# Adapter products on the pair's own two adapters, and the next pair's queries and masks issued first

**Trace summary.** The page is one execution under the profiler, slowest core; times in us unless marked ns, Lnnn a source line. Parts: engine busy times, 40 slices in busy tenths (PEclk is TensorE's granted clock), DMA queues, the critical chain, the costliest instruction groups (busy, mean ns, idle before and its releaser), DMA issues.

```text
span 1100.0 us, 24023 instructions
## 1 busy us (share of the span) xinstructions
PE 1031.8 (94%) x6438; PEld 699.2 (64%) x6438; DVE 658.4 (60%) x1928; ACT 534.8 (49%) x1337; POOL 535.1 (49%) x597
## 2 busy tenths in 40 slices
PE   8999999999459999999999999999999999999998
PEld 6767777677336666666666666666666666666665
DVE  5889897567435555555555555555555555555552
ACT  4457776575344444444444444444444454444441
POOL 3555455257565455545544545555455545554400
PEclk9999999999689999999999999999999999999999
DMA  4433533454366666666666666666666666666631
GB/s 134 134 132 119 172 123 125 145 192 162 105 184 201 215 207 200 191 216 189 185 215 199 207 198 206 197 193 184 219 200 205 192 212 192 187 195 215 204 127 53
DMA packets 95337, 196.16 MB, mean 178 GB/s; under 512 B 31346, under 2 KB 40114, under 8 KB 87110
## 3 DMA queue, kind: packets, MB, share of 16 engines
q1 hardware_dynamic: 63942, 149.49, 41.7%
q0 software_dynamic: 30784, 44.16, 14.7%
q10 hardware_dynamic: 576, 2.10, 0.5%
HBM read 195.08 MB, written 33.56 MB: 208 GB/s over the span
## 4 chain that ended last, share of the span: by engine, by line
PE 64%; ACT 3%; issue 3%; DMA 2%; POOL 1%; ACTq 0%; DVE 0%; SPq 0%; POOLq 0%; DVEq 0%
PE bank L93 23%; PE bank L1477 10%; PE bank L1452 9%; PE bank L1431 9%; PE bank L1439 7%; PE bank L1418 4%; ACT PT L1231 2%; PE bank L1408 2%; DMA QB<-qt_scratch 2%; ACT KT L1231 1%; POOL KV L1132 0%; DMA KV<-in_pool,idxs 0%; POOL KVE L1142 0%; ACTq L76 0%; PE bank L1498 0%
## 5 line engine op out<-in xcount | busy, mean ns | idle before, releaser
L1231 ACT ACTIVATE PT<-bank 112x384 f32<-112x384 f32 x256 | 111.8, 489 | 263.2 <-PE bank L1439 263.0
L1309 DVE CUSTOM_DVE_ANT_0 SM<-bank,FM 128x336 f32<-128x336 f32 x256 | 129.8, 507 | 171.4 <-PE bank L1431 147.6
L1132 POOL DMA_INDIRECT KV<-in_pool,idxs x96 | 95.4, 993 | 116.5 <-PE bank L1452 94.9
L1132 POOL DMA_INDIRECT KVE<-in_pool,idxs_e x90 | 90.6, 1007 | 121.0 <-PE bank L1452 101.1
L1240 ACT ACTIVATE PR<-SM,nb 128x336 f32<-128x336 f32 x256 | 145.9, 577 | 1.7 <-DVE nb L1313 1.5
L1142 POOL DMA_INDIRECT KV<-kv_scratch,idxs x96 | 96.3, 1004 | 62.6 <-DMA KV<-in_pool,idxs 35.7
L1431 PE MATMUL bank<-KT,QB 64*128 64x336 f32 x512 | 108.9, 503 | 16.0 <-DMA QB<-qt_scratch 10.3
L1477 PE MATMUL bank<-W,XT 128*64 128x512 f32 x512 | 123.7, 604 | 0.0
L1142 POOL DMA_INDIRECT KVE<-kv_scratch,idxs_e x93 | 92.7, 997 | 62.7 <-DMA KVE<-in_pool,idxs_e 32.4
L1231 ACT ACTIVATE KT<-bank 128x336 f32<-128x336 f32 x128 | 57.5, 450 | 132.1 <-PE bank L1418 130.1
L93 PE MATMUL bank<-wqh,XTH 128*128 128x512 f32 x256 | 105.8, 413 | 9.6 <-DVE XTL L500 6.5
(11 more groups left out here) (195 smaller groups left out, 2175.0 us busy)
## 6 DMA issues: line engine op xcount, KB each, us to landing
W<-in_w SPq DMA_DIRECT2D x64, 1024.0 KB, 5.8
FM<-mask SPq DMA_DIRECT2D x64, 168.0 KB, 3.9
X<-in_x SPq DMA_DIRECT2D x32, 256.0 KB, 2.8
x_scratch<-X SPq DMA_DIRECT2D x32, 256.0 KB, 2.0
qt_scratch<-QT SPq DMA_DIRECT2D x32, 256.0 KB, 2.9
QB<-qt_scratch SPq DMA_DIRECT2D x32, 256.0 KB, 2.9
XB<-x_scratch SPq DMA_DIRECT2D x32, 256.0 KB
BB<-in_b SPq DMA_DIRECT2D x64, 128.0 KB
```

The lines of the kernel that those rows point to most:

```text
L1132: pool.indirect_dma_start(out=KV[k][:, c, :], out_offset=None, in_=t["pool"], in_offset=bass.IndirectOffsetOnAxis(ap=idxs[k][:, c:c + 1], ...
L1231: return nc.scalar.activation(dst, src, ACT.Copy)
L1309: v.tensor_tensor_reduce(out=SM[u % 2][:, :], in0=bank[u % 2][:, 0:SPAN], in1=FM[k][:, :], scale=1.0, scalar=-3e38, op0=ALU.add, op1=ALU.m ...
```

**Starting point.**

| what | value |
|---|---|
| time, median of 3 runs | 1100.94 us (1097.38 to 1102.38) |
| the profiled execution, own time | 1101.85 us |
| its span | 1100.0 us |
| TensorE busy (products) | 1031.8 us, 94% |
| VectorE / ScalarE / GpSimd busy | 658.4 / 534.8 / 535.1 us |
| granted TensorE clock, mean | 0.984 |
| DMA packets, bytes | 95337, 196.16 MB |

**Reference program.**

```python
x = x + L0(x, cond, weights)            # per-sequence 64x64 mixing matrix
x = x + L1(x, ...)                      # paged window attention, 8 heads, 4 groups, window 256
x = x + (einsum('bsi,bio->bso', x, W[id]) + b[id][:, None, :])   # one of 16 experts per sequence
# L3: dense layer plus one of 8 low-rank adapters (rank 16) per sequence
H  = jnp.einsum('btd,od->bto', x, W)
xa = jnp.einsum('btd,brd->btr', x, A[adapter_idx])
delta = jnp.einsum('btr,bor->bto', xa, Bm[adapter_idx])
x = x + H + delta * scalings[adapter_idx][:, None, None]
```

**Patch.** A is laid out with its 512 inputs on 128 partitions and kept split, high and low side by side; B is multiplied by the scalings ahead, split and stored to DRAM scratch. For each pair SyncE copies the A parts of its two adapters within on-chip memory (2 transfers) and loads their B rows (8 transfers). The first adapter step is 8 products onto 64 rows: high and low of both adapters; a mask keeps each row's own. The second is one product over 128 stacked rows (high, low and their repeats). SyncE's order in the loop changes too.

```diff
+                    def adapters(q):
+                        numbers = [sp.value_load(aid[0:1, bass.ds(q * 2 + b, 1)], min_val=0, max_val=NA - 1)
+                                   for b in range(2)]
+                        wait(sp, s_xa, q)
+                        for b, e in enumerate(numbers):
+                            sp.dma_start(AG[:, :, b, :].bitcast(F32),
+                                         AS[:, :, :, :].rearrange("p (e k) h r -> p e (k h) r", e=NA)[:, bass.ds(e, 1)]
+                                         .bitcast(F32)).then_inc(s_ag, 16)
+                        wait(sp, s_l3, q)
+                        for s in range(4):
+                            for b, e in enumerate(numbers):
+                                row = 32 * s + RANK * b
+                                sp.dma_start(BG[row:row + RANK, :].bitcast(F32), bs_d[s // 3, bass.ds(e, 1)]
+                                             ).then_inc(s_bg, 16)
+
                     if isinstance(p, int) and p == 0:
                         sp.wait_ge(s_new[1], 16 * NCH)
+                    if isinstance(p, int) and p == 0:
+                        sp.wait_ge(s_qto, 16 * PAIRS)
+                    if attention and not last_pair(pr):
+                        queries(pr.move(1))
+                        windows(pr.move(1))
                     if attention:
                         weights(0)
                     if adapted:
                         store(p - 2)
+                    if dense:
+                        if isinstance(p, int) and p == 1:
+                            sp.wait_ge(s_bso, 32)
+                        adapters(p - 1)
...
                     sp.dma_start(XB1[:, :], x1_d[bass.ds(p, 1)]).then_inc(s_x1in, 16)
-                    if isinstance(p, int) and p == 0:
-                        sp.wait_ge(s_qto, 16 * PAIRS)
-                    if not last_pair(pr):
-                        queries(pr.move(1))
-                        windows(pr.move(1))
                     bias_rows()
                     weights(1)
...
-                        v.tensor_tensor(XAM[:, :, :], bank[1 if last_dense(p) else 7][:, 0:P].rearrange("p (b t) -> p b t", b=2),
-                                        adapt[:, bass.ds(r * 2, 2)].unsqueeze(2).to_broadcast([P, 2, T]),
+                        two = 2 * RANK
+                        wait(dve, s_l3, r)
+                        v.tensor_tensor(XAM[:, :], bank[1 if last_dense(p) else 7][0:2 * two, 0:P], amask[:, :],
                                         ALU.mult).then_inc(s_xam, 1)
-                        xam = XAM[:, :, :].rearrange("p b t -> p (b t)")
                         dve.wait_ge(s_xam, at(r, 1, 0))
-                        v.tensor_copy(XAH[:, :], xam).then_inc(s_xah, 1)
+                        v.tensor_copy(XA[0:2 * two, :], XAM[:, :]).then_inc(s_xah, 1)
+                        v.tensor_copy(XA[3 * two:4 * two, :], XAM[0:two, :])
                         dve.wait_ge(s_xah, at(r, 1, 0))
-                        low(XAL[:, :], xam, XAH[:, :]).then_inc(s_xal, 1)
+                        low(XA[2 * two:3 * two, :], XAM[0:two, :], XA[0:two, :]).then_inc(s_xal, 1)
...
                 def adapter(r, of):
                     pe.wait_ge(s_xt3, at(r, 1, 0))
-                    exact_products(mm, bank[of][:, 0:P], [(a_h[:, k, :], a_l[:, k, :], *x3t[k]) for k in range(KC)],
-                                   True, True).then_inc(s_xa, 1)
+                    pe.wait_ge(s_ag, at(r, 32, 31))
+                    for k in range(KC):
+                        high_low = AG[:, 2 * k:2 * k + 2, :, :].rearrange("p h b r -> p (h b r)")
+                        for i, part in enumerate(x3t[k]):
+                            last = mm(bank[of][0:4 * RANK, 0:P], high_low, part, start=k == 0 and i == 0,
+                                      stop=k == KC - 1 and i == 1)
+                    last.then_inc(s_xa, 1)
 
                 def adapted_sum(r, of):
                     pe.wait_ge(s_xal, at(r, 1, 0))
-                    exact_products(mm, bank[of][:, :], [(XAH[:, :], XAL[:, :], b_h[:, 0, :], b_l[:, 0, :])],
-                                   False, True).then_inc(s_l3, 1)
+                    pe.wait_ge(s_bg, at(r, 128, 127))
+                    mm(bank[of][:, :], XA[:, :], BG[:, :], start=False, stop=True).then_inc(s_l3, 1)
```

More of the change, by code:

```diff
@@ L113, in build @@
         tabw_d = nc.dram_tensor("tabw_scratch", [NB, WSLOTS], F32).ap()
+        bs_d = nc.dram_tensor("bs_scratch", [2, NA, RANK, D], F32).ap()
         x_v = t["x"].rearrange("(n p) f -> n p f", p=P)
@@ L129, in build @@
         eid = sb("eid", [1, NB], I32)
-        adapt = sb("adapt", [P, NB])
+        aid = sb("aid", [1, NB], I32)
+        amask = sb("amask", [2 * 2 * RANK, P])
         KVE = sb("KVE", [CH, 2 * NCH * KVW])
@@ L134, in build @@
         QT = sb("QT", [P, 2, KC, T])
-        NWL = KC * D * 2 + KC * P + D
+        NWL = KC * D * 2
+        NWR = NWL + KC * P + D
         wlh = sb("wlh", [P, NWL], F32R)
         wll = sb("wll", [P, NWL], F32R)
+        AS = sb("AS", [P, NA * KC, 2, RANK], F32R)
+        BSH = sb("BSH", [P, D], F32R)
+        BSL = sb("BSL", [P, D], F32R)
         def late(tile, which):
-            a, n = {"wo": (0, D), "w3": (KC * D, D), "a": (2 * KC * D, P), "b": (2 * KC * D + KC * P, D)}[which]
-            k = 1 if which == "b" else KC
-            return tile[:, a:a + k * n].rearrange("p (k n) -> p k n", k=k)
+            a = {"wo": 0, "w3": KC * D}[which]
+            return tile[:, a:a + KC * D].rearrange("p (k n) -> p k n", k=KC)
         s_const = sem("const_ready")
@@ L170, in build @@
         s_wl = sem("late_split")
+        s_bsc = sem("b_scaled")
         s_xth = sem("x1t_high")
@@ L206, in sa @@
                 return pa.enter_context(nc.sbuf_tensor(name, shape, dt))
-            wlr = sa("wlr", [P, NWL])
+            wlr = sa("wlr", [P, NWR])
+            a_raw = wlr[:, NWL:NWL + KC * P]
+            b_raw = wlr[:, NWL + KC * P:NWR]
             wqkv = wlr[:, 0:KC * 1024].rearrange("p (k n) -> p k n", k=KC)
@@ L284, in build @@
             trb = wlr[0:NB, 2 * NW:2 * NW + NB * SLOTS].rearrange("p (b s) -> p b s", s=SLOTS)
[L285 to L289, removed]
+            pni = sa("pni", [NB, 1], I32)
+            pns = sa("pns", [NB, 1], I32)
+            pnf = sa("pnf", [NB, 1])
             scal = sa("scal", [P, 1])
-            N_SMALL = 6
+            N_SMALL = 5
             block = pa.enter_context(nc.Block())
@@ L478, in indices @@
                     yield
-                    step(v.tensor_scalar(pns[:, :], pni[:, :], 4, None, ALU.arith_shift_right))
+                    step(v.tensor_scalar(pns[:, :], pni[:, :], 4, 1, ALU.arith_shift_right, ALU.bitwise_and))
                     yield
@@ L483, in indices @@
                     yield
-                    step(v.tensor_copy(adf[:, :], adi[:, :]))
+                    step(v.tensor_scalar(amask[:, T:P], f257[:, 0:T], 0.0, pnf[:, 0:1], ALU.mult, ALU.add))
                     yield
-                    step(v.tensor_scalar(adapt[:, :], adf[:, :], pnf[:, 0:1], scal[:, 0:1], ALU.is_equal, ALU.mult))
+                    step(v.tensor_scalar(amask[:, 0:T], amask[:, T:P], -1.0, 1.0, ALU.mult, ALU.add))
                     yield
@@ L626, in late_low, with scale_b, adapter_low @@
                     return run
+                def scale_b():
+                    dve.wait_ge(s_wlate, 16 * 6)
+                    v.tensor_scalar(b_raw, b_raw, scal[:, 0:1], None, ALU.mult).then_inc(s_bsc, 1)
+                def adapter_low():
+                    dve.wait_ge(s_wlh, 5)
+                    split(AS[:, :, 0, :], AS[:, :, 1, :], a_raw.rearrange("p (e r) -> p e r", r=RANK))
+                    split(BSH[:, :], BSL[:, :], b_raw).then_inc(s_wl, 1)
                 between = {p: go_on(1, rest) for p in (0, 1, 2, 4)}
@@ L635, in _ @@
                 between.update({21: go_on(1), 23: go_on(2), 26: go_on(4)})
-                between.update({27: late_low(0), 28: late_low(1), 29: late_low(2),
-                                31: in_turn(late_low(3), late_low(4))})
+                between.update({27: late_low(0), 28: in_turn(scale_b, late_low(1)), 29: late_low(2),
+                                31: in_turn(late_low(3), adapter_low)})
                 bodies(dve, body, between)
@@ L665, in _ @@
                     (kri[:, :], t["kv"].rearrange("(o b) -> o b", o=1)),
-                    (adi[:, :], t["ad"].partition_broadcast(P)),
                     (scal[:, :], t["scal"]),
@@ L670, in _ @@
                 sp.dma_start(eid[:, :], t["id"].rearrange("(o b) -> o b", o=1)).then_inc(s_wlate, 16)
+                sp.dma_start(aid[:, :], t["ad"].rearrange("(o b) -> o b", o=1)).then_inc(s_wlate, 16)
                 blocks(1)
@@ L727, in _ @@
                     24: late_weights((late(wlr, "w3"), t["w3T"].rearrange("(k p) n -> p k n", p=P))),
-                    25: late_weights((late(wlr, "a"), t["aT"].rearrange("(k p) n -> p k n", p=P)),
```

(25 more changed lines are left out.)

**Forecast.** The prediction took TensorE to bound the kernel from about 320 us on. It summed 1101 - 36 (products) - 6 (wait for queries) + 5 (waits for new transfers) = 1064 us, range 1048 to 1100.

**Outcome.** The edit hardly moved the run time (-0.34%).

The changed kernel takes 1096.26 us (median of 20 runs, 1091.06 to 1101.26) against 1100.41 us before (20 runs); the ratio is 0.9966, 95% interval 0.9952 to 0.998. Some 42 us were taken out of TensorE's products and about 4 us of it are left. The profiled execution took 1101.26 us, its span is 1099.4 us; it was the slowest of the 20, so the two profiled executions lie only 0.6 us apart (spans of 1100.0 and 1099.4 us).

The account below looks back on a forecast made before the run.

Parts of the forecast that it names:

- TensorE bounds the loop: Loop over pairs from about 320 us: TensorE busy for 194.55 of 200 us, other engines with slack; a pair takes 24.36 us.
- the sum for the products: TensorE's adapter products per pair: 0.5 to 0.8 plus 0.46 us saved, so 1.0 to 1.2 us, 32 to 40 over 32 pairs.
- The mask and split chain: On VectorE in each pair: one copy more, but it ends over 2 us before its reader, so it stays hidden.
- The second pair's wait of 8.75 us for its queries: TensorE at 320.71 us: queries issued ahead of the expert weights land in time, counted as 6 us gained.
- The new transfers have most of a pair to land: Adapter transfers in each pair: DMA engines close to full, yet time to land; 5 us of waits counted for the kernel.
- A load near 23 us a pair: DMA engines: 15.6 us of a pair rises by 5 to 9 us if a 64 B piece costs 30 to 60 ns.
- the rival that had them full at 1180 us: DMA engines: 84 ns per 64 B piece adds 11.6 us, 27 us a pair; slower by over 0.5% had chance 0.16.

**Why the forecast of 1064 us was wrong.**

The forecast said: TensorE bounds the kernel, its products get 1.0 to 1.2 us shorter per pair, a late transfer of queries gives 6 us more, and the new transfers cost 5 us of waits. Measured were 1096.3 us, about 4 us less than before, where 37 were forecast.

**The main cause** is SyncE's issue time together with GpSimd's gathers of old keys and values. SyncE got ten more transfers to issue per pair. The eight loads of B rows alone mostly hold it for 5.9 to 7.6 us of a pair of some 24 us, because they are issued right behind A copies of 64 B pieces: 0.81 us each, while with no A copies ahead they take 0.47. SyncE then issues expert weights, queries and masks at the moment when GpSimd issues its gathers; these land in 7.0 us instead of 3.4 to 4.0, the next weights wait for them, and GpSimd, which used to wait 196 us for TensorE, waits 276 us for gathers. Each of these gives the kernel all or most of its gain back: leaving out the B loads (1060.7 us), leaving out the A copies (1059.2 us), loading half of the expert weights (1061.1 us), A copies in pieces of 256 B (1071.9 us, of which some 15 us are a slower read of the stationary side). Two controls say that it is the issues and not their bytes: with the B loads cut to 1/32 of their bytes the kernel took 1095.1 us, and with no A copies but the same B bytes in sixteen issues instead of eight it took 1083.9 us instead of 1059.2, with the gathers late again at 6.3 to 7.1 us.

Point by point:

- *TensorE bounds the loop; the sum for the products is 32 to 40 us.* Right for the kernel before, and the sum slightly low; in the changed kernel TensorE no longer bounds the loop. The eight products take 0.53 us for 1.39, and the one product 0.33 for 0.79: 1.32 us a pair, 42 us. It agrees with the pair's time without A copies, 23.02 us where it was 24.36. The mask and split chain stayed hidden, as forecast: TensorE never waited for it.
- *The second pair's wait of 8.75 us for its queries goes and gives 6 us.* The wait went, most of the gain did not: the second pair's first product on its queries started at 319.7 us instead of 320.7. The first pair's first product came 1.7 us later than before (292.6 us for 290.9), and from 290 to 320 us TensorE was granted 0.50 of its clock (1.2 GHz) where it had 0.73 on average before, so that the work up to the second pair's queries took 27.2 us where it took 21.1 without the wait. And the step missed what the new order is for. With SyncE's queries and masks put back into the old order and all new transfers kept, the kernel takes 1190.4 us: the queries then stand behind the adapters' issues and TensorE waits 95.6 us for them.
- *The new transfers have most of a pair to land; 5 us of waits.* This is the step that failed. In place of 5 us of waits, TensorE waited 19.6 us for A copies and 14.8 us for keys. Besides, its granted clock was 0.97, 0.97 and 0.99 in the stretches from 320, 640 and 840 us, where it had been 0.99, 1.00 and 1.00: 18 us of full clock lost (0.03 x 320 + 0.03 x 200 + 0.01 x 230) for 3 before. Where the stretches were read closely, the loss is a short fall behind such waits: after waits of 1.11 and 1.90 us at 468 and 471 us the granted clock was 0.61 in the 3 us from 470 us and 0.50 in the next 3. The error was to ask only whether the new transfers arrive in time, in DMA engine time. SyncE's time for ten issues was not in the sum, nor was what the later order does to transfers that were there before.
- *A load near 23 us a pair if a small piece costs 30 to 60 ns.* Too high. The 64,480 packets that go away with the A copies held the 16 engines for 807 us (51.2% of 16 x 1099.4 less 48.6% of 16 x 1054.4), an estimate of 12.5 ns each. It is rough: with the same packets in SyncE's old order their time was 45.9% of 16 x 1186.6 us, which gives 8 ns. The engines' load was 0.79 of 24.4 us, 19.3 us a pair. They were never full on average, and the rival that had them full at 1180 us did not happen; the time was lost in the order of transfers, not in their sum.

A rough account of the two profiled executions: 42 us of products and 10 us of waits for queries gone, and 9 us less waiting for ScalarE's copies (16.6 to 7.8); 34 us of new waits, 15 us of clock in the loop, and 8 us at its start (6 of clock, 2 of the later beginning) came in. That leaves 4 us. The two spans differ by 0.6 us and the medians by 4; the clock is known to 0.01, so each sum here may be off by some us, and the agreement with the medians is no proof.

What stays open is how the 37 us (1059.2 to 1096.3) divide between SyncE's issue time and the shared DMA engines. Raising the issue time alone cost 25 us; no run relieved the DMA engines with the issue time held fixed, since the B issues got quicker too when the expert weights were halved (0.60 us each for 0.81). Nor did a run issue the adapter transfers from another engine than SyncE.

**What to carry to other kernels.**

An engine that issues transfers is a resource with its own time per pair: add up its issues, at the time that the timeline shows for each, before adding ten of them, and look at which transfers they push on top of which others. Where one queue's issues wait for another queue's landing (here the weights are held until gathers are in), a delay there can travel round the loop, and a kernel with 37 us in hand can lose nearly all of it with its DMA engines at 0.79 of their time. Making a copy of fewer, longer pieces brought 24 us here, and the stationary side's stride, some 15 us, had to be paid for in that choice. Merging issues, or a layout with long pieces and no stride, was not tried.

**What the runs showed of the hardware.**

- An issue on SyncE is held up by a copy of many small pieces ahead of it. Behind the A copies of 64 B pieces (1024 each) the first B load took 3.5 us in the pair at 662 us, and one B load up to 4.2 us, where the median issue is 0.37 us; the eight together mostly took 5.9 to 7.6 us, for 3.7 us without A copies and for 3.8 to 4.1 us behind copies of 256 B pieces. With the B loads left out, the load of x that came next was the one held, 2.9 us (median) for 0.37. The number of bytes of the held issue plays no part (7.0 us for eight loads with 64 B a row, at 654 us, and as long with 2 KB a row, at 662 us).
- The DMA engines themselves spent only some 8 to 12.5 ns (the estimates above) on a 64 B piece of a copy within on-chip memory. The Trainium skill (DMA: Bandwidth & Descriptors, section "Why small descriptors are slow (HBM only)") says that copies within on-chip memory are spared the penalty that small descriptors have in HBM; per byte the runs do not bear this out: the same bytes in pieces of 256 B took SyncE's queue 8451 us of engine time (49.4% of 16 x 1069.2) where the 64 B pieces took 9006 (51.2% of 16 x 1099.4), or 8714 in SyncE's old order.
- Reading the 64 columns of the stationary side with a stride of 16 bytes took 217 ns a load for 135, and the products started 0.12 us apart for 0.06. The Trainium skill (SBUF — State Buffer, section "Door 1: The DMA port swizzle (why `[64,N]` ≈ `[32,N]`)") has lines of 16 bytes, with full bandwidth only where consecutive accesses fall in the same line; a stride of four float32 values puts every access in a new line, and the measured factor of 1.6 agrees with that. The same paragraph puts how far one can stride for free at four float32 values; here a stride of exactly four was not free.
